# Local attention: the sums over a head's channels with the head pattern as the stationary operand, on four quarters of TensorE's columns

## The chip, the cores and the metric

The kernel runs on one core of one Trainium2 chip. The metric is the device time in microseconds of one launch. Before the change three runs took 5902.98, 5905.4 and 5916.2 us; the median is 5905.4 us.

## The reference, cut to what matters

The program is a decoder of four layers on x of shape (2, 1024, 256). The change lies in the self attention of layer 1, a local attention with 16 heads of 16 channels and 17 taps. In short:

```
q = ln(silu(x @ Wq) by head)                       # (2, 1024, 16, 16)
k = ln(silu(x @ Wk) by head),  v = silu(x @ Wv)
scores[b, l, h, w] = sum_d q[b, l, h, d] * k_pad[b, l + w, h, d] / 4      # w = 0..16
attn = softmax over w of (scores - (1 - soft_mask[b, l, h, w]) * 10000)
out[b, l, h, :] = sum_w attn[b, l, h, w] * v_pad[b, l + w, h, :]
x = layernorm(x + silu(out @ Wout))
```

## The kernel before, in words

Activations lie with channels on partitions: 256 channels are 2 chunks (CH) of 128 partitions, 8 heads in each. `local_attention` first projects q, k and v, normalises q and k by head and computes a penalty for each tap and head. Then it takes the two batches one after the other, each as one block with its own semaphores. In a block there are 8 tiles of 128 tokens. All engines run their own program; there is no scheduler, the order is the one written, and the waits are semaphores (`Signal`).

For tile i, with buffers chosen by u = i % 2:

- ScalarE stages q, k and v of the tile (`stage_qk`, lines 3229 and 3230; `stage_v`, line 3234).
- GpSimd multiplies q with the 17 shifted k (line 3170): two instructions, one for each chunk, each 128 partitions by 17 x 128 elements, into `qk`.
- TensorE sums over the 16 channels of each head (`add_up`, line 3191): for each chunk and tap, the 128 x 128 block of `qk` is the stationary operand and `pick` (128 x 8) the moving one. The scores come out with tokens on partitions, in bank 0 or 6.
- VectorE subtracts the penalty and does the softmax over taps (`weigh`, lines 3264 to 3270), with the exponential on ScalarE (line 3245). Lines 3266 and 3270 have both inputs in SBUF.
- TensorE turns the weights (line 3200, into bank 5), VectorE copies them to `attnT` (lines 3274 and 3275), and TensorE spreads each tap's weight over the channels of its head (line 3210): 17 matmuls for each chunk, in five groups ("quads", the last of them a single tap), through a ring of banks 1 to 4.
- VectorE multiplies each quad with v (line 3283) and, after the five quads of a chunk, sums over taps (line 3287).

One step of the loop does, on TensorE: turn tile i, spread chunk 0 of tile i, spread chunk 1, `add_up` of tile i + 2. On VectorE: copy `attnT` of tile i, `weigh` of tile i + 1, multiply and sum tile i. Ahead of the loop stand `add_up` of tiles 0 and 1 and `weigh` of tile 0. The steps of tiles 6 and 7 have no `add_up`, that of tile 7 no `weigh`.

An f32 matmul shows in the profile as two LDWEIGHTS and two MATMUL records, so the 34 matmuls of an `add_up` are 68 records.

Of the kernel before, what the change touches and what calls it, by code (L numbers as in the profile page):

```python
# [15 lines left out]
P = 128  # L16
B, T, C = 2, 1024, 256
N = B * T
CH = C // P
# [1616 lines left out]
def more_constants():  # L1636
# [17 lines left out]
    for m in range(P):  # L1654
# [8 lines left out]
    }  # L1663
    moe |= {"c_rel": f32(np.broadcast_to(np.abs(np.arange(17) - 8), (P, 17))), "c_pick": f32(p[:, None] // D == np.arange(HC)[None, :]),
            "c_half_mask": np.repeat(f32(p[:, None] // 64 == np.arange(2)[None, :]), P, axis=1),
# [1413 lines left out]
def local_attention(k):  # L3079
# [3 lines left out]
    with ExitStack() as st:  # L3083
# [52 lines left out]
        for b in range(B):  # L3136
            with k.sublayer(f"L1a{b}") as (sb, sem):
                qs, ks, vs = sb("qs", [P, 2, CH, P]), sb("ks", [P, 2, CH, P + TAPS - 1]), sb("vs", [P, 2, CH, P + TAPS - 1])
                qk, pv = sb("qk", [P, 2, CH, TAPS, P]), sb("pv", [P, CH, TAPS, P])
                pick = sb("pick", [P, HC])  # L3140
                s, top, total = sb("s", [P, TAPS, H]), sb("top", [P, H]), sb("total", [P, H])
                spread, attnT = sb("spread", [P, CH, 8, P]), sb("attnT", [P, 3, P])
                landed, turned, attnT_ready = sem("landed"), Signal(sem("turned")), Signal(sem("attnT_ready"))
                staged_qk, staged_v, qk_ready, s_ready, vstep, sub_ready, exp_ready, attn_ready, spread_ready, pv_ready, out_ready = (
                    Signal(sem(n)) for n in ("staged_qk", "staged_v", "qk_ready", "s_ready", "vstep", "sub_ready", "exp_ready", "attn_ready", "spread_ready", "pv_ready", "out_ready"))
                QUADS = [list(range(a, min(a + 4, TAPS))) for a in range(0, TAPS, 4)]
                SB = CH * len(QUADS)
                by_tap = lambda v: v.unsqueeze(1).broadcast_to([P, TAPS, H])
                heads_first = lambda v: v.rearrange("p w h -> p h w")
                s_banks = [k.ps[n][:, :TAPS * H].rearrange("p (w h) -> p w h", w=TAPS) for n in (0, 6)]  # L3150

# [8 lines left out]
                with nc.Block() as block:  # L3160
                    @block.gpsimd
                    def _(pool):
                        qk_ready.start(pool)
                        with pool.Fori(0, TTB // 2) as i2:
                            for u in range(2):
                                i = i2 * 2 + u
                                staged_qk.wait(pool, i * 2 + 2)
                                s_ready.wait(pool, i - 1)
                                for c in range(CH):
                                    pool.tensor_tensor(qk[:, u, c], qs[:, u, c, :].unsqueeze(1).broadcast_to([P, TAPS, P]),  # L3170
                                                       sliding(ks[:, u, c, :], TAPS, P), ALU.mult).then_inc(qk_ready.sem, 1)

                    @block.sync
                    def _(sp):
                        sp.dma_start(pick[:], k.inp["c_pick"]).then_inc(landed, 16)
                        sp.dma_start(spread[:].rearrange("p c w n -> p (c w n)"), k.inp["c_spread"]).then_inc(landed, 16)

                    @block.tensor
                    def _(pe):
                        s_ready.start(pe)  # L3180
                        spread_ready.start(pe)
                        turned.start(pe)
                        pe.wait_ge(landed, 32)

                        def add_up(i, u, c):

                            qk_ready.wait(pe, i * CH + c + 1)
                            if c == 0:
                                sub_ready.wait(pe, i - 1)
                            for t in range(TAPS):  # L3190
                                mm = pe.matmul(s_banks[u][:, t, ts(c, HC)], qk[:, u, c, t, :], pick[:], start=True, stop=True)  # L3191
                            if c == CH - 1:
                                mm.then_inc(s_ready.sem, 1)

                        def step(i, u, _, two_more):
# [8 lines left out]
                            for c in range(CH):  # L3204
                                for quad in QUADS:
# [5 lines left out]
                                    mm.then_inc(spread_ready.sem, 1)  # L3211
                                    n += 1
                            if two_more:
                                for c in range(CH):
                                    add_up(i + 2, u, c)
                        for i in range(2):
                            for c in range(CH):
                                add_up(i, i, c)
                        pipelined(pe, step)

                    @block.scalar
                    def _(act):
                        exp_ready.start(act)
                        staged_qk.start(act)
                        staged_v.start(act)

                        def stage_qk(i, u):
# [8 lines left out]
                        def step(i, u, more, two_more):  # L3236
                            if two_more:
                                stage_qk(i + 2, u)
                            if more:
                                exponentials(i + 1)  # L3240
                                stage_v(i + 1, 1 - u)

                        def exponentials(i):
                            sub_ready.wait(act, i + 1)
                            act.activation(s[:], s[:], ACT.Exp).then_inc(exp_ready.sem, 1)
                        stage_qk(0, 0)
                        stage_qk(1, 1)
                        exponentials(0)
                        stage_v(0, 0)
# [441 lines left out]
```

## Time and profile before

| | |
|---|---|
| median of three runs | 5905.4 us |
| profiled execution: time / span | 5911.6 us / 5909.4 us |
| mean granted TensorE clock, share of full | 0.752 |
| TensorE matmul busy | 3477.3 us (59%) |
| VectorE busy | 3174.5 us (54%) |
| ScalarE busy | 1159.0 us (20%) |
| GpSimd busy | 316.3 us (5%) |
| `add_up`, line 3191, matmul busy in both blocks | 207.6 us, 1088 records |
| spreading, line 3210, matmul busy in both blocks | 169.7 us, 1088 records |
| GpSimd's products, line 3170 | 143.3 us, 32 instructions |

Times are from the start of the span. The first block runs from 2984.7 to about 3214 us, the second from 3215.2 to about 3440 us. Busy times of TensorE merge matmuls that overlap. The clock is shown as a share of 2.4 GHz: 0.50 is the lower of its two levels and 1.00 the upper.

### The profile page before, as it was taken

How to read it: one execution, taken by the hardware profiler on the slowest of the kernel's cores; microseconds unless marked ns; L12 is line 12 of the kernel's file. 1: busy time of each engine (PE TensorE's matmuls, PEld its weight loads, DVE VectorE, ACT ScalarE, POOL GpSimd, SP SyncE). 2: the span in 40 equal slices, each digit the busy share in tenths (PEclk: the TensorE clock that was granted, in tenths of full speed). 3: DMA queues.
4: the chain of work that ended last, by engine and by line, in shares of the span. 5: the costliest groups of instructions: out<-in, count | busy, mean ns of one | idle time of the engine just before them, and what ended most of it. 6: DMA issues, size and time to landing. Idle time of an engine off the chain costs nothing. (4 is left out here: it accounts for less than half of the span.)

```text
span 5909.4 us, 65780 instructions
## 1 busy us (share of the span) xinstructions
PE 3477.3 (59%) x20012; PEld 2243.3 (38%) x20012; DVE 3174.5 (54%) x12153; ACT 1159.0 (20%) x3167; POOL 316.3 (5%) x244
## 2 busy tenths in 40 slices
PE   4550110111014874996778969347799495777997
PEld 1220000000002454885467845125545263444555
DVE  1219999999994562113245648666300103654662
ACT  1100000000002450221210019333111010231551
POOL 0000000000000002002033300000000202000000
PEclk8785555555557797998856769658688697788999
DMA  1021111110100004443000000000000232000000
GB/s 59 34 65 31 34 23 28 34 34 17 34 18 21 11 2 172 175 176 116 0 8 7 0 12 2 19 6 6 2 36 0 75 118 48 1 13 2 1 1 30
DMA packets 233732, 217.97 MB, mean 37 GB/s; under 512 B 179144, under 2 KB 213529, under 8 KB 228954
## 3 DMA queue, kind: packets, MB, share of 16 engines
q1 hardware_dynamic: 219226, 114.86, 7.1%
q0 software_dynamic: 14208, 99.63, 4.7%
q8 instruction: 126, 2.06, 0.1%
q14 instruction: 172, 1.41, 0.1%
HBM read 171.45 MB, written 42.99 MB: 36 GB/s over the span
## 5 line engine op out<-in xcount | busy, mean ns | idle before, releaser
L3468 PE MATMUL psum<-L0s_read,L0s_pick 128*32 128x512 f32 x256 | 145.3, 732 | 1254.6 <-DVE L0s_read L3491 1254.6
L3468 PEld LDWEIGHTS psum<-L0s_read,L0s_pick 128*32 128x32 f32 x256 | 32.1, 132 | 1367.8 <-issue 1367.8
L3507 DVE TENSOR_TENSOR L0s_parts<-L0s_hist,L0s_jin 128x64 f32<-128x64 f32 x2048 | 444.0, 259 | 17.6 <-DMA L0s_kin<-L0a_rows_r 17.6
L3514 DVE TENSOR_TENSOR L0s_parts<-L0s_jin,L0s_kin 128x64 f32<-128x64 f32 x2048 | 440.2, 257 | 0.0
L3518 DVE TENSOR_REDUCE L0s_hist<-L0s_parts 128x32 f32<-128x96 f32 x2048 | 431.9, 253 | 0.0
L3511 DVE TENSOR_REDUCE L0s_kin<-L0s_parts 128x2 f32<-128x32 f32 x2048 | 315.9, 186 | 0.0
L2612 PE MATMUL psum<-L0f_xc,L0f_w 128*128 128x256 f32 x1344 | 300.4, 381 | 9.5 <-DMA L0f_w<-in_L_ffn_experts,L0f_experts 9.5
L3480 ACT ACTIVATE L0s_out<-psum 32x512 f32<-32x512 f32 x32 | 18.8, 587 | 1422.5 <-PE psum L3468 1422.5
L2612 PEld LDWEIGHTS psum<-L0f_xc,L0f_w 128*128 128x128 f32 x1344 | 255.3, 191 | 44.1 <-issue 9.9
L2654 DVE TENSOR_TENSOR L0f_inner_h<-psum,L0f_gated 128x256 f32<-128x256 f32 x168 | 71.4, 425 | 366.5 <-ACT L0f_gated L2632 366.4
L3191 PE MATMUL psum<-L1a_pick,L1a_qk 128*128 128x8 f32 x1088 | 207.6, 336 | 47.6 <-POOL L1a_qk L3170 47.6
L3191 PEld LDWEIGHTS psum<-L1a_pick,L1a_qk 128*128 128x128 f32 x1088 | 206.4, 298 | 49.3 <-DMA L1a_spread<-in_c_spread 47.9
L2793 PE MATMUL psum<-L2r_h,L2r_w 128*128 128x512 f32 x512 | 220.8, 593 | 3.1 <-ACT L2r_h L2814 3.1
L3210 PE MATMUL psum<-L1a_attnT,L1a_spread 128*128 128x128 f32 (+1 forms) x1088 | 169.7, 324 | 45.0 <-DVE L1a_pv L3283 23.5
L2821 DVE COPY L2f_logits<-psum 128x32 f32 x4 | 0.8, 192 | 353.8 <-PE psum L2801 353.8
L3210 PEld LDWEIGHTS psum<-L1a_attnT,L1a_spread 128*128 128x128 f32 (+1 forms) x1088 | 159.8, 234 | 59.4 <-DVE L1a_pv L3283 26.5
L274 PE MATMUL psum<-ident,xr 128*128 128x128 f32 x352 | 90.8, 352 | 154.7 <-DVE xr L239 99.3
L3170 POOL TENSOR_TENSOR L1a_qk<-L1a_qs,L1a_ks 128x2176 f32<-128x2176 f32 x32 | 143.3, 4501 | 432.4 <-SPq L3160 271.1
L2513 POOL DMA_INDIRECT L0f_slot_rows<-L0f_send_rows,L0f_slots x32 | 31.2, 974 | 2248.1 <-DVE L0f_send_rows L2506 2239.3
L2619 PE MATMUL psum<-L0f_w,L0f_inner_h 128*128 128x256 f32 x672 | 149.0, 379 | 0.0
L2793 PEld LDWEIGHTS psum<-L2r_h,L2r_w 128*128 128x128 f32 x512 | 96.9, 190 | 127.0 <-issue 120.5
L2619 PEld LDWEIGHTS psum<-L0f_w,L0f_inner_h 128*128 128x128 f32 x672 | 127.7, 190 | 17.4
(810 smaller groups left out, 7202.9 us busy)
## 6 DMA issues: line engine op xcount, KB each, us to landing
L2f_w<-in_L_ffn_eW POOLq DMA_DIRECT2D x16, 1024.0 KB, 8.6
L0s_jin<-L0a_rows_akn SPq DMA_DIRECT2D x64, 128.0 KB, 3.0
L0s_jin<-L0a_rows_decay SPq DMA_DIRECT2D x64, 128.0 KB, 3.3
L0s_jin<-L0a_rows_kn SPq DMA_DIRECT2D x64, 128.0 KB, 3.4
L0s_jin<-L0a_rows_v SPq DMA_DIRECT2D x64, 128.0 KB, 3.3
L0f_slot_rows<-L0f_slots_zero SPq DMA_DIRECT2D x6, 1024.0 KB, 8.7
L0f_x<-L0f_slot_rows SPq DMA_DIRECT2D x24, 256.0 KB, 9.4
L0f_out_rows<-L0f_y SPq DMA_DIRECT2D x24, 256.0 KB, 9.4
```

Source lines behind the costliest of these rows:

```text
L274: mm = pe.transpose(self.turns[t % 2][:, ts(c, P)], self.k.xr[:, t, ts(c, P)], self.k.ident[:])
L2612: mm = pe.matmul(k.ps[m % 4][:, ts(half, ST)], v[:, u, c, ts(m, P)], xc[:, u, c, :], start=c == 0, stop=c == CH - 1)
L2619: mm = pe.matmul(out_bank[u][:, ts(a, C)], inner_h[:, u, m, ts(a, P)], w2[:, u, m, :], start=m == 0, stop=m == MI - 1)
L2793: mm = pe.matmul(k.ps[m % 4], w2[:, c, ts(m, P)], h1[:, c, :], start=c == 0, stop=c == MH8 - 1)
L3170: pool.tensor_tensor(qk[:, u, c], qs[:, u, c, :].unsqueeze(1).broadcast_to([P, TAPS, P]), sliding(ks[:, u, c, :], TAPS, P), ALU.mult).then ...
L3191: mm = pe.matmul(s_banks[u][:, t, ts(c, HC)], qk[:, u, c, t, :], pick[:], start=True, stop=True)
L3210: mm = pe.matmul(k.ps[1 + n % 4][:, ts(t % 4, P)], spread[:rows, c, t % 8, :], attnT[:rows, t // 8, :], start=True, stop=True)
L3468: mm = pe.matmul(k.ps[half][:BH, :], pick[:], read[:, ts(half, HALF), c, :], start=c == 0, stop=c == KD - 1)
L3507: dve.tensor_tensor(parts[g][:, 0:2], prev[:, ks].unsqueeze(1).broadcast_to([P, 2, KH, D]), jin[:, u, 0:2, :, t].unsqueeze(2).broadcast_to ...
L3511: dve.tensor_reduce(kin[:, u, 0, ks, t], parts[g][:, 0], AX.X, ALU.add, negate=True).then_inc(step[g], 1)
L3514: dve.tensor_tensor(parts[g][:, 2:4], jin[:, u, 2:4, :, t].unsqueeze(2).broadcast_to([P, 2, KH, D]), kin[:, u, 0:2, ks, t].unsqueeze(3).br ...
L3518: dve.tensor_reduce(hist[:, u, t, ks, :], parts[g][:, 1:4].rearrange("p s k j -> p k j s"), AX.X, ALU.add).then_inc(step[g], 1)
```

## The change

The roles in the sum over channels are swapped. `pick`, now a 128 x 32 pattern for each chunk that places head h in column h, is the stationary operand, and the products `qk` are the moving one, 512 columns (four taps) at a time. Quarter f of the array's columns takes taps f, f + 4, f + 8 and f + 12, so that four matmuls go to four quarters; both chunks add up in bank 7. Tap 16 is one more matmul of 128 columns for each chunk, into 32 partitions of bank 0 or 6. The sums now have heads on partitions, so ScalarE copies them to SBUF (`take_sums`, two copies), and TensorE turns them back to tokens on partitions with a selection matrix as moving operand (`turn_sums`, five matmuls). `weigh` and all that follows is as before.

On TensorE `add_up` of tile i + 2 now stands between the spreading of chunk 0 and of chunk 1 of tile i, and `turn_sums` behind chunk 1. On ScalarE `take_sums` is the last thing of a step, and ahead of the loop both `take_sums` stand ahead of the first exponential.

```diff
-                pick = sb("pick", [P, HC])
+                pick, select = sb("pick", [P, CH, 32]), sb("select", [P, 4 * H])
+                sums, last_sums = sb("sums", [P, 4, P]), sb("last_sums", [32, P])
...
                                 staged_qk.wait(pool, i * 2 + 2)
-                                s_ready.wait(pool, i - 1)
+                                sums_ready.wait(pool, 5 * (i - 1))
...
-                        def add_up(i, u, c):
-
-                            qk_ready.wait(pe, i * CH + c + 1)
-                            if c == 0:
-                                sub_ready.wait(pe, i - 1)
-                            for t in range(TAPS):
-                                mm = pe.matmul(s_banks[u][:, t, ts(c, HC)], qk[:, u, c, t, :], pick[:], start=True, stop=True)
-                            if c == CH - 1:
-                                mm.then_inc(s_ready.sem, 1)
+                        def add_up(i, u):
+
+                            qk_ready.wait(pe, (i + 1) * CH)
+                            sums_taken.wait(pe, i * 2)
+                            for c in range(CH):
+                                for f in range(4):
+                                    mm = pe.matmul(k.ps[7][ts(f, 32), :].rearrange("p (a t) -> p a t", a=4), pick[:, c, :], qk[:, u, c, f:TAPS - 1:4, :],
+                                                   start=c == 0, stop=c == CH - 1, tile_position=(0, 32 * f), skip_group_check=True)
+                                    if c == CH - 1:
+                                        mm.then_inc(sums_ready.sem, 1)
+                            sub_ready.wait(pe, i - 1)
+                            for c in range(CH):
+                                mm = pe.matmul(last_bank[u], pick[:, c, :], qk[:, u, c, TAPS - 1, :], start=c == 0, stop=c == CH - 1,
+                                               tile_position=(0, 0), skip_group_check=True)
+                            mm.then_inc(sums_ready.sem, 1)
+
+                        def turn_sums(i, u):
+
+                            sums_taken.wait(pe, (i + 1) * 2)
+                            flat = s_banks[u].rearrange("p w h -> p (w h)")
+                            for a in range(4):
+                                pe.matmul(flat[:, ts(a, 4 * H)], sums[:, a, :], select[:], start=True, stop=True)
+                            pe.matmul(flat[:, 16 * H:TAPS * H], last_sums[:], select[:32, 0:H], start=True, stop=True).then_inc(s_ready.sem, 1)
...
+                                if two_more and c == 0:
+                                    add_up(i + 2, u)
                             if two_more:
-                                for c in range(CH):
-                                    add_up(i + 2, u, c)
+                                turn_sums(i + 2, u)
                         for i in range(2):
-                            for c in range(CH):
-                                add_up(i, i, c)
+                            add_up(i, i)
+                            turn_sums(i, i)
...
+                        def take_sums(i, u):
+                            sums_ready.wait(act, 5 * (i + 1))
+                            s_ready.wait(act, i)
+                            act.copy(sums[:].rearrange("p a t -> p (a t)"), k.ps[7]).then_inc(sums_taken.sem, 1)
+                            act.copy(last_sums[:], last_bank[u]).then_inc(sums_taken.sem, 1)
...
                             if more:
                                 exponentials(i + 1)
                                 stage_v(i + 1, 1 - u)
+                            if two_more:
+                                take_sums(i + 2, u)
...
                         stage_qk(0, 0)
                         stage_qk(1, 1)
+                        take_sums(0, 0)
+                        take_sums(1, 1)
                         exponentials(0)
```

TensorE, in a step of the loop, before: from the last quad of chunk 1 (line 3210, one tap) to the turning of the next tile (line 3200). `L87` is a wait's register work.

```order
L3210 MATMUL psum<-L1a_attnT,L1a_spread 128x128
L87 ISA
L3191 MATMUL psum<-L1a_pick,L1a_qk 128x8 x17
L87 REGISTER_ALU
L3191 MATMUL psum<-L1a_pick,L1a_qk 128x8 x17
L87 REGISTER_ALU
L3200 MATMUL psum<-ident,L1a_s 128x128 x2
```

The same step now, in two pieces: from the last tap of chunk 0 (line 3230 is the spreading now) to the first quad of chunk 1, and from the last tap of chunk 1 to the turning of the next tile (line 3220).

```order
L3230 MATMUL psum<-L1a_attnT,L1a_spread 128x128
L87 ISA x2
L3197 MATMUL psum<-L1a_qk,L1a_pick 32x512 x8
L3203 MATMUL psum<-L1a_qk,L1a_pick 32x128 x2
L87 REGISTER_ALU
L3230 MATMUL psum<-L1a_attnT,L1a_spread 128x128 x4
```

```order
L3230 MATMUL psum<-L1a_attnT,L1a_spread 128x128
L3212 MATMUL psum<-L1a_select,L1a_sums 128x64 x4
L3213 MATMUL psum<-L1a_select,L1a_last_sums 128x16
L87 REGISTER_ALU
L3220 MATMUL psum<-ident,L1a_s 128x128 x2
```

The 34 matmuls behind chunk 1 are gone; 10 stand between the chunks, and 5 behind chunk 1.

ScalarE, the head of the first block, before:

```order
L3229 COPY L1a_qs<-L1a_qT 128x256
L3230 COPY L1a_ks<-L1a_kp 128x288
L3229 COPY L1a_qs<-L1a_qT 128x256
L3230 COPY L1a_ks<-L1a_kp 128x288
L3245 ACT_TABLE_LOAD
L3245 ACTIVATE L1a_s<-L1a_s 128x272
```

and now (line 3275 is the exponential):

```order
L3257 COPY L1a_qs<-L1a_qT 128x256
L3258 COPY L1a_ks<-L1a_kp 128x288
L3252 COPY L1a_sums<-psum 128x512
L3253 COPY L1a_last_sums<-psum 32x128
L3252 COPY L1a_sums<-psum 128x512
L3253 COPY L1a_last_sums<-psum 32x128
L3275 ACT_TABLE_LOAD
L3275 ACTIVATE L1a_s<-L1a_s 128x272
```

Four copies came ahead of the table load and of the first exponential.

## Rows read from the trace of the kernel before

**Rows 1.** The head of the page.

```profile
span 5909.4 us, 65780 instructions
```

**Rows 2.** Waits, both blocks: engine line, waited for, us in total, times, longest.

```profile
DVE L1a_attnT L3274 <- PE psum L3200: 116.0, 14, 11.8
DVE L1a_s L3264 <- PE psum L3191: 42.2, 2, 21.1
DVE L1a_pv L3283 <- PE psum L3210: 18.9, 33, 2.2
...
PE psum L3210 <- DVE L1a_pv L3283: 23.5, 16, 1.5
```

**Rows 3.** Timeline, step of tile 1: start, duration, engine, line, operation, idle before.

```profile
3049.20 0.42 DVE L3274 COPY L1a_attnT<-psum 128x256 f32<-128x256 f32 x1 [9.89 <-PE psum L3200]
...
3049.95 10.12 PE L3210 MATMUL psum<-L1a_attnT,L1a_spread 128*128 128x128 f32 x66 [0.78 <-DVE L1a_attnT L3275]
...
3050.84 0.44 DVE L3266 TENSOR_TENSOR L1a_s<-L1a_s,L1a_top 128x272 f32<-128x272 f32 x1
...
3052.72 0.44 DVE L3270 TENSOR_TENSOR L1a_s<-L1a_s,L1a_total 128x272 f32<-128x272 f32 x1
3052.94 8.96 POOL L3170 TENSOR_TENSOR L1a_qk<-L1a_qs,L1a_ks 128x2176 f32<-128x2176 f32 x2 [20.06 <-ACT L1a_ks L3230]
...
3056.97 3.97 DVE L3287 TENSOR_REDUCE L1a_qT<-L1a_pv 128x2176 f32 x1
3060.86 2.66 DVE L3283 TENSOR_TENSOR L1a_pv<-psum,L1a_vs 128x512 f32<-128x512 f32 x5
...
3062.00 12.31 PE L3191 MATMUL psum<-L1a_pick,L1a_qk 128*128 128x8 f32 x68
3063.67 3.83 DVE L3287 TENSOR_REDUCE L1a_qT<-L1a_pv 128x2176 f32 x1
...
3075.08 0.42 DVE L3274 COPY L1a_attnT<-psum 128x256 f32<-128x256 f32 x1 [7.58 <-PE psum L3200]
```

**Rows 4.** Timeline, head of the first block.

```profile
2985.75 17.62 POOL L3170 TENSOR_TENSOR L1a_qk<-L1a_qs,L1a_ks 128x2176 f32<-128x2176 f32 x4 [194.60 <-SPq L3160]
2986.14 1.28 ACT L3245 ACT_TABLE_LOAD   x1
...
2990.28 29.16 PE L3191 MATMUL psum<-L1a_pick,L1a_qk 128*128 128x8 f32 x136 [35.88 <-POOL L1a_qk L3170]
3004.96 0.44 DVE L3264 TENSOR_TENSOR L1a_s<-psum,L1a_penalty 128x272 f32<-128x272 f32 x1 [21.13 <-PE psum L3191]
...
3020.20 0.42 DVE L3274 COPY L1a_attnT<-psum 128x256 f32<-128x256 f32 x1 [11.80 <-PE psum L3200]
```

**Rows 5.** Timeline, head of the second block.

```profile
3216.06 17.61 POOL L3170 TENSOR_TENSOR L1a_qk<-L1a_qs,L1a_ks 128x2176 f32<-128x2176 f32 x4 [76.53 <-SPq L3160]
...
3250.52 0.42 DVE L3274 COPY L1a_attnT<-psum 128x256 f32<-128x256 f32 x1 [11.80 <-PE psum L3200]
```

**Rows 6.** Stretches: us, TensorE busy (records), weight loads, clock; spreading twice, then `add_up`.

```profile
3050.00:3054.00 4.00, 4.00 (x19) 4.00 (x20) 0.50 0.00 0
...
3057.00:3060.00 3.00, 3.00 (x28) 2.88 (x26) 1.00 0.00 0
...
3066.00:3072.00 6.00, 6.00 (x29) 6.00 (x30) 0.50 0.01 3
```

**Rows 7.** Layer 3's attention on quarters: timeline of TensorE; then line 1509's stretch (clock 0.99).

```profile
5139.81 0.40 PE L1509 MATMUL psum<-L3a_a_prob,L3a_ones 128*32 128x128 f32 x8
5140.03 0.40 PE L1512 MATMUL psum<-L3a_a_prob,L3a_vp 128*32 128x128 f32 x8
...
5132.00:5228.00 96.00, 47.77 (x952) 28.59 (x952) 0.99 0.01 3
```

**Rows 8.** Groups by line elsewhere: 512-column matmuls, ScalarE's 512-element copy out of PSUM.

```profile
L2793 PE MATMUL psum<-L2r_h,L2r_w 128*128 128x512 f32 x512 | 220.8, 593 | 3.1 <-ACT L2r_h L2814 3.1
...
L2092 ACT COPY L3x_a_probT<-psum 128x512 f32<-128x512 f32 x32 | 18.8, 586 | 43.6 <-PE psum L2119 43.6
```

More of the change, by code:

```diff
@@ L1663, in more_constants @@
     }
-    moe |= {"c_rel": f32(np.broadcast_to(np.abs(np.arange(17) - 8), (P, 17))), "c_pick": f32(p[:, None] // D == np.arange(HC)[None, :]),
+    moe |= {"c_rel": f32(np.broadcast_to(np.abs(np.arange(17) - 8), (P, 17))), "c_pick": f32((p[:, None, None] // D + HC * np.arange(CH)[None, :, None] == np.arange(32)[None, None, :]).reshape(P, -1)),
+            "c_select": f32((p[:, None] // 32 * H + p[:, None] % 32 == np.arange(4 * H)[None, :]) & (p[:, None] % 32 < H)),
             "c_half_mask": np.repeat(f32(p[:, None] // 64 == np.arange(2)[None, :]), P, axis=1),
@@ L3149, in local_attention @@
                 heads_first = lambda v: v.rearrange("p w h -> p h w")
+                last_bank = [k.ps[n][0:32, 3 * P:4 * P] for n in (0, 6)]
                 s_banks = [k.ps[n][:, :TAPS * H].rearrange("p (w h) -> p w h", w=TAPS) for n in (0, 6)]
@@ L3174, in _ @@
                     def _(sp):
-                        sp.dma_start(pick[:], k.inp["c_pick"]).then_inc(landed, 16)
+                        sp.dma_start(pick[:].rearrange("p c n -> p (c n)"), k.inp["c_pick"]).then_inc(landed, 16)
+                        sp.dma_start(select[:], k.inp["c_select"]).then_inc(landed, 16)
                         sp.dma_start(spread[:].rearrange("p c w n -> p (c w n)"), k.inp["c_spread"]).then_inc(landed, 16)
@@ L3182, in _ @@
                         turned.start(pe)
-                        pe.wait_ge(landed, 32)
-                        def add_up(i, u, c):
-                            qk_ready.wait(pe, i * CH + c + 1)
-                            if c == 0:
-                                sub_ready.wait(pe, i - 1)
-                            for t in range(TAPS):
-                                mm = pe.matmul(s_banks[u][:, t, ts(c, HC)], qk[:, u, c, t, :], pick[:], start=True, stop=True)
-                            if c == CH - 1:
-                                mm.then_inc(s_ready.sem, 1)
+                        sums_ready.start(pe)
+                        pe.wait_ge(landed, 48)
+                        def add_up(i, u):
[18 more added lines that the diff above has]
+                            pe.matmul(flat[:, 16 * H:TAPS * H], last_sums[:], select[:32, 0:H], start=True, stop=True).then_inc(s_ready.sem, 1)
                         def step(i, u, _, two_more):
@@ L3225, in _ @@
                         staged_v.start(act)
+                        sums_taken.start(act)
+                        def take_sums(i, u):
[3 more added lines that the diff above has]
+                            act.copy(last_sums[:], last_bank[u]).then_inc(sums_taken.sem, 1)
                         def stage_qk(i, u):
```

1 line of the change is left out of this document (added).

## Prediction

> **What bounds the kernel now.** I read the page's line table first, to find line 3191, then the waits of the two blocks, then the timeline of one step, then stretches of it for the clock. In the waits VectorE waits 14 times, 116.0 us in all, for TensorE's turning of the weights (line 3200), and hardly for anything else [rows 2]. The timeline shows why. VectorE starts a step at 3049.20 and ends it with the second sum over taps at 3063.67 + 3.83 = 3067.5; the next step starts at 3075.08, after 7.58 us of idling [rows 3]. TensorE meanwhile is never free: spreading from 3049.95, `add_up` from 3062.00 for 12.31 us, and right behind it the turning that VectorE waits for. So TensorE sets the period of 25.88 us, of which VectorE needs 3067.5 - 3049.2 = 18.3 us, some 0.8 us of that being waits for quads.
>
> `add_up` is bad work for TensorE. Each record streams 8 columns behind a full weight load: 29 records in 6 us, 207 ns each, at the lower clock [rows 6]. The clock goes down under it: in this step spreading runs at 107 ns a record with the clock at 1.00 (28 in 3 us), but at 211 ns with 0.50 (19 in 4 us), and the latter is what the start of spreading gets, behind `add_up` [rows 6].
>
> **The change part by part.**
>
> *Removed:* 34 matmuls, 68 records, 12.31 us in this step, at the very place that VectorE waits for.
>
> *Added, the sums.* A 512-column record takes 220.8 / 512 = 0.43 us at the upper clock [rows 8], 0.86 us at the lower. Four quarters run side by side: in layer 3, eight records (four matmuls) of 128 columns start every 5140.03 - 5139.81 = 0.22 us with the clock at 0.99 [rows 7], the time of two such records (0.107 us each) [rows 6] alone. So 8 matmuls of 512 columns cost 2 x 2 x 0.43 = 1.7 us, and tap 16, four records of 128 columns on one quarter, 0.43 us: 2.15 us at the upper clock, 4.3 at the lower. Were the quarters not side by side, it would be 8 x 0.86 + 0.43 = 7.3 us, and 14.6. These are the ends; I take 2.15, since the same form stands there with other widths [rows 7], and 0.6 us on top for two changes of tiling and the end of the last matmul (an estimate between 0 and 1).
>
> *Added, ScalarE.* A copy of 512 elements takes 0.586 us [rows 8]; with the small one some 0.8 us. ScalarE is nearly idle here, but GpSimd's next products now start only behind it (below).
>
> *Added, turning back.* Ten records bound by weight loads, as `add_up` was: 10 x 0.107 = 1.1 us, or 2.1 at the lower clock, behind chunk 1.
>
> *The new step.* With 0 at VectorE's `attnT` copy: spreading of chunk 0 starts at 0.75 and has 34 records, 3.6 us at the upper and 7.2 at the lower clock. The clock rose between 3054 and 3057 [rows 6], that is 5 to 8 us into the step; so chunk 0 ends at about 6.5 to 7.5. The sums end at 9.5 to 10.3. Chunk 1 then gives its first quad (8 records, 0.86 us) at 10.5 to 11.3, and VectorE wants it when its first sum over taps is over: 3060.86 - 3049.20 = 11.66 [rows 3]. The later quads come every 0.86 us, four by 14, and VectorE takes 2.66 us for all five. So they hold VectorE up by 0 to 0.2 us. Chunk 1 ends by 13.9, the turning back by 15.4, the turning of the next tile by 16, and VectorE is busy until 18.3. VectorE is now the bound, and its waits for line 3200 go to zero. What is late next is nothing on TensorE: it has 2 to 3 us of slack.
>
> GpSimd: its products of tile i + 3 start behind the sums (10), the copies (0.8) and staging (0.75), at 11.5, take 8.96 us [rows 3] and end at 20.5; they are wanted at 18.2 + 7 = 25. They are hidden by 4.5 us. The queue of ScalarE holds behind `take_sums` only the next staging and an exponential that is wanted 9 us later.
>
> *Steady saving.* Of the 14 waits two, 11.8 us each, belong to the heads [rows 4, 5]. The other twelve are 116.0 - 23.6 = 92.4 us, and all of it goes. The waits for quads of chunk 0, most of the 18.9 us [rows 2], stay, for the clock at a step's start is as before, TensorE having idled. The new period is 25.9 - 7.7 = 18.2 us.
>
> *Heads.* Before, from GpSimd's start to the first `attnT` copy: 3020.20 - 2985.75 = 34.45 us, and 34.46 in the second block [rows 4, 5]. Now: tile 0's products end at 8.8, sums at the lower clock with their end at 13.6, copies 14.4, turned at 16.8. Tile 1's products end at 17.6, its sums at 22.3, copies 23.1. The first exponential stands behind these copies, and in the first block so does its table load, 1.28 us [rows 4], which the waits hid before: 24.4. Exponential 0.4, the rest of the softmax 1.4, turning 1.1: 27.4, and 26.1 in the second block. Saved 7.1 + 8.3 = 15.4 us.
>
> *Sum.* 92.4 + 15.4 = 107.8 us. The profiled execution took 5911.6 us (span 5909.4 us) [rows 1], 6.2 above the median of the runs. 5911.6 - 107.8 = 5803.8; against the median 5905.4 - 107.8 = 5798 us. Loads: `pick` grows and `select` is new, but TensorE needs them only when tile 0's products are done, 4.4 us later than before. Cost nothing.
>
> **The rivals.**
>
> *A. GpSimd's products hold VectorE back.* Before, GpSimd started just behind VectorE's last instruction with two SBUF inputs: line 3270 at 3052.72 for 0.44, GpSimd at 3052.94 [rows 3]. That pair took 8.96 us against 17.62 / 2 = 8.81 with VectorE idle [rows 4], about as much more as the two overlap (0.22). Everything else beside it had one SBUF input. Now the overlap is real. In the head GpSimd works on tile 2 from 25.8 to 34.7, and line 3266 of the first step comes at 27.4 + 1.64 = 29.0. If it must wait for the GpSimd instruction under way, it waits until 30.3, or 34.7 if the second gets in first: 1.3 to 5.7 us, less 0.8 us that TensorE was late anyhow. In later steps GpSimd ends at 20.5 and line 3266 comes at 18.2 + 1.64 = 19.8, a wait of 0.7 that this slack hides. Together up to 10 us: 5800 to 5808, taken as 5804. The Trainium skill, SBUF — State Buffer, section Who interferes with whom, says so: a VectorE instruction with two SBUF inputs and a GpSimd instruction that reads SBUF exclude each other, and whichever started first keeps the port for its whole length. The 8.96 against 8.81 agrees with it, weakly.
>
> *B. The clock stays low longer.* TensorE now idles some 3 us a step. If the clock rose only behind the sums: chunk 0 ends at 8, sums at 12.8, chunk 1 is spread by 16.9, VectorE ends at 20.8. Twelve steps x 2.6 = 31 us: 5829. If it never rose, 24.7 us a step: 5876. Against it: sums and spreading stream without a gap for 12 us, and behind 4 us of spreading the clock did rise.
>
> *C. The quarters run one after another, at the upper clock:* sums 7.3 us, chunk 1 starts at 14.5, the step takes 14.5 + 8.1 = 22.6, and each head takes some 46 us instead of 34.5: 5905.4 - 12 x 3.3 + 23 = 5889. Layer 3 speaks against it [rows 7].
>
> *D. Slower than before:* the same at the lower clock. Sums 14.6 us, chunk 1 from 23 to 30, a step of 34.4: 5905.4 + 12 x 8.5 + 23 = 6030. It is slower from the point where the sums take over 8.5 us in a step (8.5 + 7.3 + 8.1 = 23.9, which with the heads gives back all). Low clock and no side by side are both needed.
>
> **How the numbers follow.** My forecast 0.55 (own range 5788 to 5808), A 0.18, B 0.15, C 0.07, D 0.03, no change for a cause not seen 0.02. The likeliest is 5798. Below, the quads' waits could shrink too (18.9 us in all): 5783. Above, B's first case: 5829, and a little more: 5836. A difference of 0.2%, 12 us, is about what can be told from no change. Faster 0.94, same 0.03, slower 0.03.
>
> **What would show it.** Right: VectorE's wait for the turning of weights is gone except in the heads, a step takes about 18.2 us, the new 512-column records come four abreast, eight in about 0.86 us at the upper clock; the span from GpSimd's start to the first `attnT` copy is 26 to 28 us. A: line 3266 longer or preceded by idling in the first step of each block, ending with a GpSimd instruction. B: VectorE waits for quads of chunk 1, clock 0.50 there. C: the eight records 3.4 us or more. The forecast is wrong if a step takes over 20 us or if the wait for the turning survives.

## The result, and the profile after

The changed kernel took 5806.87 us (median of 4 runs, 5801.2 to 5808.44), the kernel before 5907.63 us on the same chip (4 runs). The ratio is 0.9826, with a 95% interval of 0.9809 to 0.9843. The forecast was 5798 us, a ratio of 0.9818 to the time it started from. On another chip (x_after, 5 runs, and 9 of the kernel before) the ratio was 0.9821 (0.9808 to 0.9835). So the change makes the kernel 1.7 to 1.8% faster, and both intervals are clear of 1.

The profiled execution took 5806.37 us and its span is 5804.2 us, 105.2 us less than in [rows 1]. The head of its page and the table of busy times:

```profile
span 5804.2 us, 64610 instructions
PE 3332.6 (57%) x19402; PEld 2073.2 (36%) x19404; DVE 3182.0 (55%) x12153; ACT 1170.6 (20%) x3199; POOL 314.8 (5%) x244
```

The line numbers have moved: turning of the weights is line 3220, spreading 3230, `weigh` 3296 to 3302 (its second instruction with two SBUF inputs is 3302, the first 3298; they were 3270 and 3266), the `attnT` copies 3306 and 3307, multiply 3315, sum over taps 3319. The sums are 3197 and 3203, their copies 3252 and 3253, turning back 3212 and 3213. In the waits of the two blocks (columns as in [rows 2], where these lines are 3200, 3191 and 3210) the long one is gone:

```profile
DVE L1a_attnT L3306 <- PE psum L3220: 1.6, 2, 1.0
DVE L1a_s L3296 <- PE psum L3213: 34.7, 2, 17.6
DVE L1a_pv L3315 <- PE psum L3230: 17.3, 30, 2.2
```

VectorE's 14 waits for the turning of weights, 116.0 us, have become two of 1.6 us together, one in each head. The wait for quads is what it was, 17.3 us against 18.9. The timeline shows the steps of tiles 0, 1 and 2, as far as they are needed (columns as in [rows 3]):

```profile
2983.35 17.61 POOL L3174 TENSOR_TENSOR L1a_qk<-L1a_qs,L1a_ks 128x2176 f32<-128x2176 f32 x4 [194.42 <-ACT L1a_ks L3258]
...
2992.26 3.64 PE L3197 MATMUL psum<-L1a_qk,L1a_pick 128*32 128x512 f32 x16 [40.34 <-POOL L1a_qk L3174]
...
3009.78 0.42 DVE L3306 COPY L1a_attnT<-psum 128x256 f32<-128x256 f32 x1 [1.00 <-PE psum L3220]
...
3011.42 1.97 DVE L3298 TENSOR_TENSOR L1a_s<-L1a_s,L1a_top 128x272 f32<-128x272 f32 x1
3013.88 0.62 DVE L3300 TENSOR_REDUCE L1a_total<-L1a_s 128x16 f32<-128x272 f32 x1 [0.50 <-ACT L1a_s L3275]
...
3014.82 3.17 DVE L3302 TENSOR_TENSOR L1a_s<-L1a_s,L1a_total 128x272 f32<-128x272 f32 x1
...
3031.25 0.41 DVE L3306 COPY L1a_attnT<-psum 128x256 f32<-128x256 f32 x1
...
3048.78 0.41 DVE L3306 COPY L1a_attnT<-psum 128x256 f32<-128x256 f32 x1
3049.52 6.99 PE L3230 MATMUL psum<-L1a_attnT,L1a_spread 128*128 128x128 f32 x34 [3.67 <-DVE L1a_attnT L3307]
3050.41 0.44 DVE L3298 TENSOR_TENSOR L1a_s<-L1a_s,L1a_top 128x272 f32<-128x272 f32 x1
...
3056.43 1.92 PE L3197 MATMUL psum<-L1a_qk,L1a_pick 128*32 128x512 f32 x16
3058.17 0.60 PE L3203 MATMUL psum<-L1a_qk,L1a_pick 128*32 128x128 f32 x4
...
3063.89 3.89 DVE L3319 TENSOR_REDUCE L1a_qT<-L1a_pv 128x2176 f32 x1
3067.70 0.41 DVE L3306 COPY L1a_attnT<-psum 128x256 f32<-128x256 f32 x1
```

Three readings:

- *Where the time went, the steps.* An `attnT` copy follows the last sum over taps at once (3063.89 + 3.89 = 3067.78, copy at 3067.70): VectorE no longer idles at the end of a step. The step of tile 2 takes 3067.70 - 3048.78 = 18.9 us. The ten steps of tiles 1 to 5 (five in each block), counted from one `attnT` copy to the next, take 17.5 to 19.1 us and have a mean of 18.19 us.
- *Where it went, the head.* From GpSimd's start to the first `attnT` copy it is 3009.78 - 2983.35 = 26.43 us, and 25.32 us in the second block, against 34.45 and 34.46 in [rows 4, 5].
- *What did not go.* The step of tile 0 takes 3031.25 - 3009.78 = 21.5 us, and 22.3 us in the second block. There lines 3298 and 3302 last 1.97 and 3.17 us, where the same instruction takes 0.44 us in the step of tile 2.

The bookkeeping over both blocks: heads 8.0 + 9.1 = 17.2 us; from the first `attnT` copy of a block to that of tile 6, 88.0 us (158.27 and 155.31 us before, 112.39 and 113.21 after); the step of tile 6, which had no sums before either, -1.1 us. Together 104.1 of the 105.2 us.

### The profile page after: what moved, and what is told of

It is laid out like the page before. It is cut to its first block and busy times, and to the rows that moved or that the text cites. A ratio compares the mean times of both kernels' runs of the same rounds, so it can differ in the third digit from the quotient of the medians.

```text
span 5804.2 us, 64610 instructions
## 1 busy us (share of the span) xinstructions
PE 3332.6 (57%) x19402; PEld 2073.2 (36%) x19404; DVE 3182.0 (55%) x12153; ACT 1170.6 (20%) x3199; POOL 314.8 (5%) x244
## 5 line engine op out<-in xcount | busy, mean ns | idle before, releaser
L3539 DVE TENSOR_TENSOR L0s_parts<-L0s_hist,L0s_jin 128x64 f32<-128x64 f32 x2048 | 442.6, 258 | 17.5 <-DMA L0s_kin<-L0a_rows_r 17.5
L3512 ACT ACTIVATE L0s_out<-psum 32x512 f32<-32x512 f32 x32 | 18.8, 587 | 1420.3 <-PE psum L3500 1420.3
L2620 PEld LDWEIGHTS psum<-L0f_w,L0f_inner_h 128*128 128x128 f32 x672 | 127.7, 190 | 17.4
L3319 DVE TENSOR_REDUCE L1a_qT<-L1a_pv 128x2176 f32 (+1 forms) x32 | 125.1, 3909 | 3.9 <-DVE L1a_pv L3315 1.9
L274 PEld LDWEIGHTS psum<-ident,xr 128*128 128x128 f32 x352 | 42.4, 167 | 214.3 <-DVE xr L239 196.5
```

The source lines that it names most:

```text
L274: mm = pe.transpose(self.turns[t % 2][:, ts(c, P)], self.k.xr[:, t, ts(c, P)], self.k.ident[:])
L2620: mm = pe.matmul(out_bank[u][:, ts(a, C)], inner_h[:, u, m, ts(a, P)], w2[:, u, m, :], start=m == 0, stop=m == MI - 1)
L3319: dve.tensor_reduce(qT[:, c, b * T:(b + 1) * T][:, ts(i, P)], pv[:, c].rearrange("p w t -> p t w"), AX.X, ALU.add).then_inc(out_ready.sem, 1)
L3539: dve.tensor_tensor(parts[g][:, 0:2], prev[:, ks].unsqueeze(1).broadcast_to([P, 2, KH, D]), jin[:, u, 0:2, :, t].unsqueeze(2).broadcast_to ...
```

## Experiments

What was to be told apart: which part of the change carries the gain (the place of the sums, or the four quarters), and what the long first step is. My theory for the second was rival A's mechanism. The others were the clock, and ScalarE's order in the head. Edits are against the changed kernel, except where another is named. The experiments ran on three chips, so they are compared by their ratios to the kernel before on the same chip; differences of medians are given only within one chip.

### One part alone: the quarters, the place, the old matmuls at the new place

**x_full.** `pick` widened to all 128 output rows, so that the four quarters run one after another:

```diff
-        mm = pe.matmul(k.ps[7][ts(f, 32), :]..., pick[:, c, :], qk[:, u, c, f:TAPS - 1:4, :],
-                       start=c == 0, stop=c == CH - 1, tile_position=(0, 32 * f), ...)
+        mm = pe.matmul(k.ps[7][:, :]..., pick[:, c, f, :], qk[:, u, c, f:TAPS - 1:4, :],
+                       start=c == 0 and f == 0, stop=c == CH - 1 and f == 3, ...)
```

> The change, but with the pattern of a quarter widened to 128 columns that are zero outside that quarter, so that the eight 512-column matmuls of a tile use the whole array and follow one another. Theory (the quarters run side by side and that is what makes the sums short): the eight take 6.8 us at the upper clock instead of 1.9, chunk 1 comes 5 us later, a step of the loop takes 21.5 to 23 us instead of 18.3, and the kernel takes some 50 to 90 us more than the changed one: 5860 to 5895. Rival (width does not matter, the gain is only that the sums left the end of the step): a step stays at 18 to 19 us and the time within 15 us of the changed one, 5800 to 5820.

Measured: 5893.44 us, ratio 0.996 (0.9946 to 0.9974). The timeline of its step of tile 2, sums and VectorE's next wait:

```profile
3055.07 7.13 PE L3198 MATMUL psum<-L1a_qk,L1a_pick 128*128 128x512 f32 x16
...
3063.89 0.69 DVE L3316 TENSOR_TENSOR L1a_pv<-psum,L1a_vs 128x512 f32<-128x512 f32 x1 [4.20 <-PE psum L3231]
```

The same 16 records take 7.13 us instead of 1.92, 3.7 times as long, at the upper clock, and chunk 1's first quad is late by 4.20 us for VectorE. Steps take 23.9 us (3047.52, 3071.41, 3095.32), a little over the 21.5 to 23 expected, and the first step of each block 27.7 and 28.9; the waits for quads are 84.7 us instead of 17.3. Of the changed kernel's gain, 0.0134 to 0.0139 of the time before, some 80 us, hangs on the four quarters running at once; by the two traces it is 83 us from GpSimd's first product to the last `attnT` copy.

This is rival C made on purpose. That its time lies near C's price of 5889 us is luck: C had steps of 22.6 us, and the twelve of tiles 0 to 5 took 24.7 on average; C had heads of 46 us, and they took 32.4 and 31.4. The two errors cancel.

**x_place.** The sums at their old place, behind chunk 1:

```diff
-                                if two_more and c == 0:
-                                    add_up(i + 2, u)
                             if two_more:
+                                add_up(i + 2, u)
                                 turn_sums(i + 2, u)
```

> The change, but the sums of tile i + 2 stand behind chunk 1 again, as before the change. Theory (the sums are so short now that VectorE sets the step wherever they stand, with 2 to 3 us of slack on TensorE): the step grows by 0 to 2 us, since the copies of ScalarE are now waited for by TensorE: 5805 to 5830. Rival (the place is what brings the gain): the step grows by 4 us or more, 5860 or above.

Measured: 5831.54 us, 0.9858 (0.9842 to 0.9875); against 0.9826 and 0.9821 that is some 20 us slower than the changed kernel. The steps of tiles 1 to 5 grew by 3.1 us on average, not by 0 to 2, and the time lies just above the 5830 expected. The reason expected, that the sums' copies make TensorE wait, is not the main one: VectorE's waits for the turning of weights are 6.0 us in all. The groups by line over both blocks (columns as in [rows 8]) show the two instructions of `weigh` with two SBUF inputs, lines 3297 and 3301 here:

```profile
L3301 DVE TENSOR_TENSOR L1a_s<-L1a_s,L1a_total 128x272 f32<-128x272 f32 x16 | 39.7, 2478 | 0.5
L3297 DVE TENSOR_TENSOR L1a_s<-L1a_s,L1a_top 128x272 f32<-128x272 f32 x16 | 21.5, 1345 | 0.5
```

and the timeline of one step shows where they stand:

```profile
3033.63 9.06 POOL L3174 TENSOR_TENSOR L1a_qk<-L1a_qs,L1a_ks 128x2176 f32<-128x2176 f32 x2 [11.89 <-ACT L1a_ks L3257]
3036.83 1.54 DVE L3297 TENSOR_TENSOR L1a_s<-L1a_s,L1a_top 128x272 f32<-128x272 f32 x1
3039.82 3.17 DVE L3301 TENSOR_TENSOR L1a_s<-L1a_s,L1a_total 128x272 f32<-128x272 f32 x1
```

Means of 2478 and 1345 ns, where one that is not held takes 440. The sums end later, so ScalarE stages later, so GpSimd's pair begins 1.6 us before the end of a step (copy of `attnT` at 3035.20) and lies over the `weigh` that follows. Every step up to that of tile 5 is now like the first step of the changed kernel: 21.0 us here, 20.7 to 23.0 in all. Line 3297 ends at 3036.83 + 1.54 = 3038.37, just behind the end of the pair's first instruction (3038.08); line 3301 at 3042.99, just behind the end of the pair (3042.69).

**x_between.** The kernel before, with only its old narrow matmuls moved between the chunks (edit against the kernel before):

```diff
+                                if two_more and c == 0:
+                                    for c2 in range(CH):
+                                        add_up(i + 2, u, c2)
-                            if two_more:
-                                for c in range(CH):
-                                    add_up(i + 2, u, c)
```

> The kernel before with one edit: its 34 narrow matmuls stand between chunk 0 and chunk 1 instead of behind chunk 1; the roles are not swapped. Theory (TensorE's work in a step sets it, and the narrow matmuls are that work): no gain from the place alone, a step of 26 to 28 us, 5905 to 5940. Rival (the place brings the gain): a step clearly under 25 us and under 5880.

Measured: 5935.4 us, 1.0035 (1.002 to 1.0049): slower than before. Its timeline, step of tile 1:

```profile
3055.40 12.42 PE L3191 MATMUL psum<-L1a_pick,L1a_qk 128*128 128x8 f32 x68
...
3069.76 0.69 DVE L3283 TENSOR_TENSOR L1a_pv<-psum,L1a_vs 128x512 f32<-128x512 f32 x1 [9.70 <-PE psum L3210]
```

The wait goes from the end of the step to its middle, 9.70 us here; the waits for quads are 137.2 us in both blocks (18.9 in [rows 2]). Steps take 27.4 us, and some 30.6, where 26 to 28 was expected. The place by itself buys nothing; it costs 0.35%.

### The long first step: is it the SBUF inputs?

**x_psum.** `top` and `total` of the softmax lie in PSUM (unused columns of banks 0 and 6) instead of SBUF. Lines 3299 and 3303 then have one SBUF input; nothing else is changed, GpSimd's work is the same and lies at the same point of the step.

```diff
+                            top, total = (k.ps[(0, 6)[u]][:, ds(288 + H * n, H)] for n in range(2))
...
-                            dve.tensor_tensor(s[:], s[:], by_tap(top[:]), ALU.subtract)...
+                            dve.tensor_tensor(s[:], s[:], by_tap(top), ALU.subtract)...
```

> The change, but the maximum and the sum of the softmax lie in PSUM instead of SBUF, so that the two VectorE instructions of a step that subtract and multiply have one input in SBUF instead of two. Nothing else moves. Theory (a GpSimd instruction that runs keeps a VectorE instruction with two SBUF inputs waiting to its end): in the first step of each block the two take 0.44 us each instead of 1.97 and 3.17 (2.33 and 3.15 in the second block), the step 17 to 18.5 us instead of 21.5 and 22.3, and the kernel takes 6 to 9 us less than the changed one, 5797 to 5801. Rival (they are long for another reason, such as a late operand or PSUM): they stay as long and the time stays within 2 us of the changed one.

Measured: 5803.48 us, 0.981 (0.9794 to 0.9827). The timeline of its first step:

```profile
3014.01 8.85 POOL L3174 TENSOR_TENSOR L1a_qk<-L1a_qs,L1a_ks 128x2176 f32<-128x2176 f32 x2 [7.63 <-ACT L1a_ks L3258]
3016.86 0.44 DVE L3299 TENSOR_TENSOR L1a_s<-L1a_s,psum 128x272 f32<-128x272 f32 x1
3018.76 0.44 DVE L3303 TENSOR_TENSOR L1a_s<-L1a_s,psum 128x272 f32<-128x272 f32 x1
```

Both run at 0.44 us right under a GpSimd pair of 8.85 us, and in both blocks no instance is longer (means 437 and 436 ns). The first steps are 18.8 and 19.2 us instead of 21.5 and 22.3, 5.8 us less together (17 to 18.5 was expected; 0.9 us of the first one is now waits for quads, which the hold-up had covered). So the hold-up needs a second input in SBUF; the clock and TensorE are not its cause. That the kernel's time fell is not shown by this run, since the intervals of 0.981 and 0.9821 overlap. The next run shows it where the hold-up is in every step.

**x_place_psum.** The old place of the sums and the PSUM edit together, and **x_after**, the changed kernel once more, on the same chip.

> The changed kernel as it is, beside the next ones on the same chip. Every theory: a ratio of 0.982 to 0.983, about 105 us under the kernel before, and the first step of each block over 21 us.

> The sums behind chunk 1 as in the run with the old place, and the maximum and sum of the softmax in PSUM. Theory (the old place costs its 20 us because GpSimd's products then lie over VectorE's softmax in every step and hold it up by 1.1 and 2.7 us, and next to nothing because TensorE is late): the steps fall from 20.9 to 18 to 19 us and the time to within 8 us of the changed kernel, ratio 0.981 to 0.983. Rival (the old place makes TensorE late for VectorE): the steps stay over 20 us, ratio 0.985 or above.

Measured: x_after 5807.36 us, 0.9821 (0.9808 to 0.9835), first steps of 21.5 and 22.3 us again. x_place_psum 5800.0 us, 0.9808 (0.9794 to 0.9821), where x_place was 5831.54 and 0.9858. The groups of its two instructions:

```profile
L3298 DVE TENSOR_TENSOR L1a_s<-L1a_s,psum 128x272 f32<-128x272 f32 x16 | 7.0, 438 | 0.5
L3302 DVE TENSOR_TENSOR L1a_s<-L1a_s,psum 128x272 f32<-128x272 f32 x16 | 7.0, 437 | 0.5
```

The intervals of x_place and x_place_psum lie apart: the hold-up alone cost the ratio 0.005, some 30 us. By the two traces, from GpSimd's first product to the last `attnT` copy, it is 361.6 - 324.0 = 37.6 us. By the means it was longer, (2478 + 1345 - 438 - 437) x 16 = 47 us; 9.5 us of that fell on waits for quads, which were 7.8 us in x_place and are 17.3 here. With the hold-up gone the old place is no worse than the new one (x_psum: 0.981). The ratio came out just under the 0.981 to 0.983 expected, and the steps took 17.4 to 19.0 us. So the new place is worth something only because it moves GpSimd's pair away from `weigh`; for TensorE's sake it was not needed.

### What is left: the head, the clock, the bound

**x_head.** ScalarE's order alone: in the head it stages tile 2 and does the first exponential before it copies tile 1's sums, and in the loop it stages tile i + 3 at the end of step i. GpSimd's work moves earlier: away from the `weigh` of tile 1, which stands in the first step, and under that of tile 0, which stands in the head.

```diff
...
                         take_sums(0, 0)
-                        take_sums(1, 1)
+                        stage_qk(2, 0)
                         exponentials(0)
                         stage_v(0, 0)
+                        take_sums(1, 1)
...
```

> The change with ScalarE's head reordered: tile 2 is staged and the first exponential done before the second copy of sums, and in the loop the staging of tile i + 3 stands at the end of step i instead of the start of step i + 1 (the same place in the queue). Theory (the first step of a block is long because GpSimd's products of tile 2 lie over VectorE's softmax, and the head because the exponential stands behind the copies): GpSimd is done or nearly done with tile 2 when the first step begins, the first step takes 17.5 to 19 us instead of 21.5 and 22.3, the head shrinks by 1 to 2 us, in all 8 to 12 us less than the changed kernel, a ratio to the kernel before of 0.9806 to 0.9812. Rival (the first step is long for the cold clock or a late operand): the ratio stays at 0.982 to 0.983.

Measured: 5801.36 us, 0.9807 (0.9794 to 0.982). In its timeline GpSimd does six instructions in a row:

```profile
2987.61 26.82 POOL L3174 TENSOR_TENSOR L1a_qk<-L1a_qs,L1a_ks 128x2176 f32<-128x2176 f32 x6 [197.11 <-ACT L1a_ks L3258]
```

```profile
3003.64 1.88 DVE L3303 TENSOR_TENSOR L1a_s<-L1a_s,L1a_top 128x272 f32<-128x272 f32 x1
...
3006.96 3.18 DVE L3307 TENSOR_TENSOR L1a_s<-L1a_s,L1a_total 128x272 f32<-128x272 f32 x1
...
3012.49 0.43 DVE L3311 COPY L1a_attnT<-psum 128x256 f32<-128x256 f32 x1 [2.35 <-PE psum L3220]
...
3014.14 0.59 DVE L3303 TENSOR_TENSOR L1a_s<-L1a_s,L1a_top 128x272 f32<-128x272 f32 x1
```

Both first steps, here from one start of `weigh` to the next, take 17.7 us (3013.03 to 3030.73, 3183.62 to 3201.36): the long first step goes when GpSimd's work no longer lies over it, with both inputs still in SBUF. But the hold-up has not gone, it has moved. In the head the same two lines now last 1.88 and 3.18 us, and it costs nothing there: TensorE turns tile 0's weights only behind tile 1's sums, so VectorE still waits 2.35 us for them; the heads even fall from 26.4 and 25.3 to 24.9 us both. The ratio's interval overlaps that of the changed kernel, so the gain is shown by the trace alone.

**x_warm.** Three matmuls of 512 columns, whose result nobody reads, behind each turning of the weights, so that TensorE does not idle before spreading.

```diff
                             mm.then_inc(turned.sem, 1)
+                            for _ in range(3):
+                                pe.matmul(k.ps[7], k.ident[:], k.xT[:, 0, 0:512], start=True, stop=True)
```

> The change with three more matmuls of 512 f32 columns behind each turning of the weights, into bank 7, where nothing needs them; they keep TensorE streaming while it would idle. Theory (VectorE's remaining waits for quads, 17.3 us, are there because the clock is down at the start of a step, and it is down because TensorE idled before): the clock stays at its upper level through the step, the waits for quads of the steps shrink to under 5 us, and the time falls by 5 to 12 us, ratio 0.981. Rival (the waits are not the clock's, or the filler itself delays the spreading): no gain or up to 30 us lost.

Measured: 5795.14 us, 0.9804 (0.9791 to 0.9818). The same stretch of 18 us in the two kernels (columns: us, TensorE busy and records, weight loads, VectorE, ScalarE, GpSimd, clock, DMA, GB/s). The changed kernel:

```profile
3049.00:3067.00 18.00, 15.27 (x101) 12.99 (x101) 15.65 (x20) 2.12 (x6) 7.99 (x3) 0.78 0.00 0
```

x_warm:

```profile
3049.00:3067.00 18.00, 15.25 (x107) 11.32 (x107) 17.07 (x22) 2.12 (x6) 9.69 (x3) 1.00 0.00 0
```

and x_warm's wait for quads in both blocks:

```profile
DVE L1a_pv L3317 <- PE psum L3232: 3.4, 6, 1.3
```

The clock is 1.00 instead of 0.78, the waits for quads fall from 17.3 to 3.4 us, and the steps of tiles 1 to 5 from 18.2 to 17.3 (the first ones stay at 21.5 and 21.9). So these waits, which the forecast left in place, are the price of the lower level at a step's start.

**x_act.** ScalarE makes the two `attnT` copies instead of VectorE (the ring of PSUM banks then runs on from tile to tile):

```diff
+                        def take_attnT(i):
+                            turned.wait(act, i + 1)
+                            act.copy(attnT[:, 0:2, :], ...).then_inc(attnT_ready.sem, 1)
+                            act.copy(attnT[:TAPS * H - 2 * P, 2, :], ...).then_inc(attnT_ready.sem, 1)
...
-                            dve.tensor_copy(attnT[:, 0:2, :], ...).then_inc(attnT_ready.sem, 1)
-                            dve.tensor_copy(attnT[:TAPS * H - 2 * P, 2, :], ...).then_inc(attnT_ready.sem, 1)
```

> The change with the two copies of the turned weights done by ScalarE instead of VectorE (and the ring of spreading banks counted on from step to step). Theory (VectorE sets the step): the step falls by the copies' 0.6 us and by most of the waits for quads, since spreading now starts while VectorE still sums the tile before: 16.8 to 17.5 us a step instead of 18.3, 14 to 22 us less than the changed kernel, ratio 0.979 to 0.980. Rival (something else, ScalarE's or GpSimd's chain, would set it soon, or GpSimd's products move over the softmax): less than 5 us gained, with the two-input instructions of VectorE over 1 us long in the steps.

Measured: 5789.44 us, 0.9787 (0.9774 to 0.98), an interval that lies below both of the changed kernel. Work taken from VectorE is time gained: behind the first steps, which still take 21.3 and 22.1, steps of 16.7 to 19.1 us. The run does not tell the copies from the edit of the ring, which was made with them. In its waits, and in its groups by line:

```profile
DVE L1a_pv L3320 <- PE psum L3230: 4.1, 13, 1.0
```

```profile
L3305 DVE TENSOR_TENSOR L1a_s<-L1a_s,L1a_top 128x272 f32<-128x272 f32 x16 | 16.3, 1018 | 0.6
```

Quads wait less too (4.1 us): spreading starts while VectorE is still at its second sum, and the clock is 0.97 from 3053 to 3071 us. The run does not tell the one from the other. The mean of 1018 ns is 9 us in all over 440. Some 7 of them are the four instances in the heads and first steps (1.92, 2.26, 1.93 and 2.60 us), held as in the changed kernel. The other 2.3 us are new: with the shorter step GpSimd's pair reaches the `weigh` of five later steps, which then takes 0.81 to 0.99 us.

**x_best** and **x_best_psum.** x_head and x_act together, then the PSUM edit on top.

> The reordered head and ScalarE's copies of the turned weights together. Theory: the gains add, 22 to 32 us less than the changed kernel, ratio 0.9772 to 0.979. Rival (GpSimd's products, which now start earlier in the step, meet the softmax): the sum is less than the larger of the two alone.

> Reordered head, ScalarE's copies of the turned weights, and maximum and sum in PSUM. Theory (some of the two-input instructions still meet GpSimd in the head): 0 to 6 us less than without PSUM, ratio 0.976 to 0.9773. Rival (nothing is left of the hold-up): no difference.

Measured: x_best 5780.83 us, 0.9773 (0.976 to 0.9786); x_best_psum 5767.23 us, 0.9754 (0.9741 to 0.9767). The second is the fastest kernel of the study, 40 us under the changed kernel on the same chip (5807.36). One of its two instructions (the other has the same row), and its wait for quads:

```profile
L3311 DVE TENSOR_TENSOR L1a_s<-L1a_s,psum 128x272 f32<-128x272 f32 x16 | 7.0, 437 | 0.5
```

```profile
DVE L1a_pv L3326 <- PE psum L3230: 2.6, 7, 1.0
```

In the first block a step is now 16.7 to 16.8 us, five times alike (starts of `weigh` at 3030.31, 3047.05, 3063.79 to 3113.99), which is VectorE's own instructions and 0.5 us of waiting for the exponential. What the PSUM edit gave x_best is less clear. It was expected to give 0 to 6 us; by the ratios it is 0.0019, some 11 us, with intervals that overlap. In x_best the two instructions had means of 840 and 782 ns, (840 + 782 - 2 x 437) x 16 = 12 us over 437 ns, but 4.2 us of that stand in the first head and cost nothing there (GpSimd's start to `weigh` of tile 1: 25.1 us in both kernels). By the traces x_best_psum is 6.6 us shorter from GpSimd's first product to the start of the output projection, of 13.9 us in the span; the other 7.3 us lie behind it, in code that the two share, and no run shows why.

## Why the prediction was right, and where it was not

- **VectorE's waits for the turning of weights.** They were to go outside the heads, and they went (116.0 to 1.6 us). TensorE now waits for VectorE, 3.7 us in the step of tile 2, where 2 to 3 were forecast.
- **The step of 18.2 us.** Right on average for tiles 1 to 5: 18.19 us. In the step of tile 2 chunk 0 took 6.99 us, ending at 7.7 us into the step (forecast 6.5 to 7.5, so just outside); the sums ended at 3058.77, that is at 10.0 (forecast 9.5 to 10.3). The waits for quads stayed, 17.3 us.
- **The sums at 2.15 us at the upper clock.** 1.92 for the eight matmuls and 0.60 for tap 16, the two overlapping: 2.34 us. The four quarters run side by side, as the form of [rows 7] had said; x_full shows 7.13 us without it. The 0.6 us that was added for changes of tiling was too much by 0.4.
- **The heads.** Forecast 27.4 and 26.1, measured 26.43 and 25.32: 17.2 us saved instead of 15.4. The first sums took the low clock as forecast (3.64 us); their turning back was done by 15.6 where 16.8 was put, and tile 1's sums ended at 21.5 instead of 22.3.
- **The step that failed: the first step of each block.** The sum gave all twelve steps 18.2 us. Two took 21.5 and 22.3, together 7.3 us more, so the term of 92.4 us came out as 88.0. It did not fall by the whole 7.3, because 92.4 us less than the 313.6 of before is 18.4 us a step and not 18.2: the first block's first step had taken 29.0 us before, 9.89 of it waiting, so 19.1 were left of it [rows 3, 4]. The prediction had the cause in hand as rival A, at 0.18, and put it beside the sum instead of in it. Its mechanism is true. The instruction that runs on GpSimd holds the one on VectorE, 1.97 us instead of 0.44, until it ends. VectorE then gets in between the two of GpSimd's pair, and the other holds line 3302 in its turn, 3.17 us. The excess is 4.3 us in the first block and 4.6 in the second, 8.9 in all, within the 1.3 to 5.7 us that A had for a step. A spoke of line 3266 alone. That both instructions are held, and that VectorE gets in between GpSimd's two, it did not see. x_psum and x_place_psum take the second SBUF input away, x_head takes GpSimd's work away from the first step, and with either the long first step is gone. This is the rule of the Trainium skill, SBUF — State Buffer, section Who interferes with whom, that the prediction had cited for A: with one SBUF input instead of two, 0.44 instead of 1.97 and 3.17 us, under the same GpSimd instructions. By that rule the weight of A should have been larger than the weak evidence of 8.96 against 8.81 us gave it.
- **A's arithmetic for the later steps.** It had GpSimd end 0.7 us after line 3266 came. In the step of tile 2 line 3298 starts at 3050.41 and takes 0.44 us, and GpSimd's pair (its row in the changed kernel's timeline is below) had just ended: 3041.49 + 8.86 = 3050.35, a margin of 0.06 us. In the eight steps of tiles 2 to 5 the margin is 0.04 to 0.16 us. So nothing was held there at all, but the slack that A relied on was not what saved it: GpSimd had started 10.2 us into the step of tile 1 and not 11.5 (in the step of tile 2 it started at 11.6, but that step was 18.9 us long). That it just clears is luck, and x_place shows what lies on the other side of it.

```profile
3041.49 8.86 POOL L3174 TENSOR_TENSOR L1a_qk<-L1a_qs,L1a_ks 128x2176 f32<-128x2176 f32 x2 [9.66 <-ACT L1a_ks L3258]
```

- **Rivals B, C and D.** B did not happen: the 512-column records ran at the upper level in the loop, 1.92 us for 16 in eleven of the twelve steps (2.68 in the second block's first). C and D are excluded by the same row.
- **From the profile to the median.** The profiled executions differ by 105.2 us, where the sum had 107.8. The rest of the 8.9 us between 5798 and 5806.9 is not in the kernel. The sum was subtracted from a median of three runs, 5905.4, 6.2 us below the profiled execution, 5911.6; the changed kernel's profiled execution lay at its median. Nine runs each on three other chips gave the kernel before 5912.9 to 5914.6. As a ratio the forecast was 0.9818, and the intervals of both measured ones hold it.
- **What the number alone says.** Little: 5806.9 lies in the forecast's own range by 1.1 us, in A's 5800 to 5808 too, and nearer to A's 5804. The kernel did part of what A said. The sum is near since its errors were small and partly opposite: the heads saved 1.8 us more than forecast, the steps 4.4 less, the step of tile 6 lost 1.1. It is the trace that shows the forecast's mechanism, and A's beside it.

Open: what makes up the last 1.1 us of the span's 105.2, and the step of tile 6 in the second block, 18.54 us instead of 17.05. No run was made for them.

## What to carry to other kernels

When one engine's wait is removed, everything timed against that wait slides: look for pairs that were apart only because the engine idled, above all a VectorE instruction with two SBUF inputs and a GpSimd instruction. Where they meet, put the small operand into PSUM or move GpSimd's work, and the order of the queues matters far less. And cost the first iteration by its own timeline: its neighbours are those of the head, not those of the loop.

## What the runs showed of the hardware that I had not expected

- A pair of back-to-back GpSimd instructions is no single block: VectorE's held instruction gets in between them and is done 0.3 us behind the end of the first (3011.42 + 1.97 = 3013.39, against 3008.59 + 4.49 = 3013.08). The next instruction of that kind is then held for all that is left of the second. The GpSimd pair pays for it too, a little: 9.06 us in x_place, against 8.85 in x_psum; it is the second of the two that is longer, 4.66 against 4.45 us.
- The head of the block already had such a hold-up, 1.14 us for line 3298 at 3000.12, under the end of GpSimd's first four instructions. It cost nothing, because the exponential behind it waited for ScalarE anyhow (6.15 us).
- Three matmuls a step whose result nobody reads made the steps shorter: the clock went from 0.78 to 1.00 in the stretch shown, the waits for quads from 17.3 to 3.4 us, the steps from 18.2 to 17.3 us. The time went from 0.9821 to 0.9804 of before, with intervals that overlap, so it does not show the gain by itself.
